# Attention scores in a fused FFN-attention-FFN kernel: one native fp32 product, or three fp32r products of split queries and keys

## The diff under test

The rotated sum goes back into `by_cos`; ScalarE copies it to a high part in fp32r, GpSimd subtracts that to give the low part. Each score product becomes three fp32r products (high by high, high by low, low by high), on the same 64-row halves. The splits stand at fixed places in the queues of ScalarE (`rotated_high`) and GpSimd (`rotated_low`), and the scores of a pair wait for its last low part (`qk_lo_up`). Tiles of early FFN steps move from the old q and k tiles to parts of the value tile v.

```diff
-        qk = [[sb(f"{kind}{i}", [P, T]) for i in range(2)] for kind in "qk"]
+        qk = [[[sb(f"{kind}_{part}{i}", [P, T], F32R) for part in ("hi", "lo")] for i in range(2)] for kind in "qk"]
...
-        early = by_cos + swapped + qk[0] + qk[1]
+        early = by_cos + swapped + [v[:, i, 0:HP, :].rearrange("p h d -> p (h d)") for i in range(KB)]
...
                 def scores(m, group):
                     if group == 0:
-                        pe.wait_ge(rotated_up, 2 * m + 2)
+                        pe.wait_ge(qk_lo_up, 2 * m + 2)
...
                     for j in js:
-                        for e in range(2):
-                            rows = slice(D * e, D * e + D)
-                            last = nc.tensor.matmul(s_bank(m, group, e)[:, S_AT[j]:S_AT[j] + (j + 1) * P],
-                                                    qk[0][m % 2][rows, j * P:(j + 1) * P],
-                                                    qk[1][m % 2][rows, 0:(j + 1) * P],
-                                                    start=False, stop=(j == js[-1]), skip_group_check=True)
-                            if j == js[-1]:
-                                last.then_inc(s_ps, 1)
+                        for i, (a, b) in enumerate(((0, 0), (0, 1), (1, 0))):
+                            for e in range(2):
+                                rows = slice(D * e, D * e + D)
+                                last = nc.tensor.matmul(s_bank(m, group, e)[:, S_AT[j]:S_AT[j] + (j + 1) * P],
+                                                        qk[0][m % 2][a][rows, j * P:(j + 1) * P],
+                                                        qk[1][m % 2][b][rows, 0:(j + 1) * P],
+                                                        start=False, stop=(j == js[-1] and i == 2), skip_group_check=True)
+                                if j == js[-1] and i == 2:
+                                    last.then_inc(s_ps, 1)
...
+                def rotated_high(r):
+                    kind, m = r % 2, r // 2
+                    act.wait_ge(rotated_up, r + 1)
+                    if m > 1:
+                        act.wait_ge(s_ps, 6 * (m - 1))
+                    copy(qk[kind][m % 2][0][:], by_cos[kind][:]).then_inc(qk_hi_up, 1)
+
                 def ffn_step(k, own, layer):
...
+                    if 0 in layer and k - 1 in START_AT:
+                        rotated_high(START_AT.index(k - 1))
...
                     take_unit(m, 0)
+                    if 0 < m < HEAD_PAIRS - 1:
+                        rotated_high(2 * (m + 1) + 1)
                     take_unit(m, 1)
                     if more:
                         exps(m + 1, 0)
...
                     take_unit(m, 3)
                     if more:
                         exps(m + 1, 1)
+                    if m + 2 < HEAD_PAIRS:
+                        rotated_high(2 * (m + 2))
...
+                    if 0 in layer and k - 1 in START_AT:
+                        rotated_low(START_AT.index(k - 1))
...
                     tt(swapped[kind][:], swapped[kind][:], rot[kind][:, T:], ALU.mult).then_inc(sin_up, 1)
                     pool.wait_ge(sin_up, r + 1)
-                    if m > 1:
-                        pool.wait_ge(s_ps, 6 * (m - 1))
-                    tt(qk[kind][m % 2][:], by_cos[kind][:], swapped[kind][:], ALU.add).then_inc(rotated_up, 1)
+                    tt(by_cos[kind][:], by_cos[kind][:], swapped[kind][:], ALU.add).then_inc(rotated_up, 1)
+
+                def rotated_low(r):
+
+                    kind, m = r % 2, r // 2
+                    pool.wait_ge(qk_hi_up, r + 1)
+                    hi, lo = qk[kind][m % 2]
+                    tt(lo[:], by_cos[kind][:], hi[:].bitcast(F32), ALU.subtract).then_inc(qk_lo_up, 1)
...
                 def head_pair(m):
+                    if 0 < m < HEAD_PAIRS - 1:
+                        rotated_low(2 * (m + 1) + 1)
...
                     if m + 2 < HEAD_PAIRS:
                         rotate(2 * (m + 2) + 1)
+                        rotated_low(2 * (m + 2))
...
-                    need(dve, rotated_up, r - 1)
+                    need(dve, qk_lo_up, r - 1)
                     nc.vector.tensor_mul(by_cos[kind][:], qk_ps[:], rot[kind][:, 0:T])
```

More of the change, by code:

```diff
@@ L348, in program @@
         proj_ps, proj_taken, sin_up, rotated_up = sem("proj_ps"), sem("proj_taken"), sem("sin_up"), sem("rotated_up")
+        qk_hi_up, qk_lo_up = sem("qk_hi_up"), sem("qk_lo_up")
         v_ps, v_up = sem("v_ps"), sem("v_up")
```

## The computation

```python
x = x + 0.5 * ffn(layernorm(x))       # 32 experts, top 8 of 2 of 4 groups, and a shared one
x = x + attention(layernorm(x))
x = x + 0.5 * ffn(layernorm(x))
# x: 16 sequences of 512 tokens of 128 values, float32

# attention: 16 heads of 64
q, k = rotary_embedding(q), rotary_embedding(k)
scores = einsum('bqhd,bkhd->bhqk', q, k) / 8
scores = where(tril, scores, -1e9)
out = einsum('bhqk,bkhd->bqhd', softmax(scores), v)
return out.reshape(batch, seq_len, 1024) @ W_out
```

## The kernel as it stood

| | |
|---|---|
| median of 3 runs | 420.48 us (418.16 to 422.45) |
| profiled execution's own time | 420.44 us |
| its span on the slowest core | 418.6 us (cores: 407.5 to 418.6) |
| busy over the span | PE 92%, PEld 57%, DVE 63%, ACT 49%, POOL 42% |
| busy in 190 to 220 us, attention | PE 30.00, DVE 22.29, ACT 19.48, POOL 15.33 us of 30 |
| granted TensorE clock in 190 to 220 us | 1.00 |
| DMA share in 190 to 220 us | 0.08 |

### Profiler output for the unedited kernel

The page is one execution under the profiler, slowest core; times in us unless marked ns, Lnnn a source line. Parts: engine busy times, 40 slices in busy tenths (PEclk is TensorE's granted clock), DMA queues, the critical chain, the costliest instruction groups (busy, mean ns, idle before and its releaser), DMA issues.

```text
span 418.6 us, 5898 instructions; the slowest of 8 cores (407.5 to 418.6 us)
## 1 busy us (share of the span) xinstructions
PE 384.3 (92%) x1893; PEld 239.5 (57%) x1893; DVE 262.5 (63%) x642; ACT 203.6 (49%) x495; POOL 177.6 (42%) x150
## 2 busy tenths in 40 slices
PE   5989899998979999999999999998948999799996
PEld 3543456676635656656665565654516567567773
DVE  1685468559857656667665665766456446985565
ACT  3552112546547646656666465644616344344442
POOL 1238100367563364444444236507300165555551
PEclk9989999999999999999999999999978999999999
DMA  6930000590000000000000000210451000000000
GB/s 148 274 114 2 0 0 2 170 333 0 2 0 0 27 26 27 27 25 14 27 26 19 21 25 27 72 58 0 126 136 43 0 1 2 1 1 27 1 0 27
DMA packets 7278, 19.16 MB, mean 46 GB/s; under 512 B 1648, under 2 KB 2544, under 8 KB 6992
## 3 DMA queue, kind: packets, MB, share of 16 engines
q1 hardware_dynamic: 6096, 15.44, 12.5%
q0 software_dynamic: 432, 3.15, 2.5%
q10 hardware_dynamic: 720, 0.20, 0.2%
HBM read 15.04 MB, written 3.74 MB: 45 GB/s over the span
## 4 chain that ended last, share of the span: by engine, by line
PE 60%; DMA 10%; DVE 10%; POOL 7%; issue 7%; ACT 3%; SPq 2%; DVEq 0%; POOLq 0%; ACTq 0%
PE misc_ps L751 7%; PE gate_or_scores L705 4%; PE out_or_transposed L728 4%; DMA stage<-in_w_ffn 4%; PE up_or_scores L705 4%; PE out_or_transposed L594 4%; PE weights_or_transposed L728 3%; DMA w_split_scratch<-w 3%; PE qk_ps L453 3%; DMA inv_bc<-inv_scratch 3%; PE misc_ps L764 2%; PE weights_or_transposed L585 2%; PE up_or_scores L453 2%; PE up_or_scores L455 2%; PE up_or_scores L454 2%
## 5 line engine op out<-in xcount | busy, mean ns | idle before, releaser
L1065 POOL TENSOR_TENSOR hidden_lo<-hidden,hidden_hi 128x512 fp32r<-128x512 f32 x44 | 58.7, 1334 | 70.4 <-ACT hidden_hi L924 70.1
L918 ACT ACTIVATE hidden<-gate_or_scores 128x512 f32<-128x512 f32 x60 | 35.8, 598 | 78.6 <-PE gate_or_scores L455 65.4
L1369 DVE TENSOR_TENSOR hidden<-hidden,up_or_scores 128x512 f32<-128x512 f32 x60 | 41.0, 684 | 43.1 <-PE up_or_scores L455 36.1
L751 PE MATMUL misc_ps<-e_cols,v 128*64 128x512 f32 (+3 forms) x256 | 40.6, 459 | 8.4 <-DVE stage L1445 4.7
L1141 POOL TENSOR_TENSOR swapped<-swapped,rot_q 128x512 f32<-128x512 f32 x16 | 20.4, 1276 | 65.5 <-DVE swapped L1413 65.5
L1348 DVE TENSOR_TENSOR hidden<-hidden,weights_or_transposed 128x512 f32<-128x512 f32 x57 | 38.8, 681 | 6.4 <-PE weights_or_transposed L585 6.4
L924 ACT CAST hidden_hi<-hidden 128x512 fp32r<-128x512 f32 x51 | 31.2, 613 | 4.1 <-DVE hidden L1348 3.7
L1420 DVE TENSOR_REDUCE neg_max<-gate_or_scores 128x1 f32<-128x256 f32 (+2 forms) x64 | 27.5, 480 | 8.8 <-PE gate_or_scores L705 8.7
L986 ACT COPY e_cols<-out_or_transposed 128x512 f32<-128x512 f32 x32 | 18.8, 588 | 28.4 <-PE out_or_transposed L728 28.4
L751 PEld LDWEIGHTS misc_ps<-e_cols,v 128*64 128x64 f32 x256 | 16.4, 141 | 28.0 <-issue 17.6
L1420 DVE TENSOR_REDUCE neg_max<-up_or_scores 128x1 f32<-128x256 f32 (+2 forms) x64 | 27.5, 480 | 7.4 <-PE up_or_scores L705 7.4
(11 more groups left out here) (218 smaller groups left out, 892.5 us busy)
## 6 DMA issues: line engine op xcount, KB each, us to landing
inv_bc<-inv_scratch SPq DMA_DIRECT2D x32, 128.0 KB, 2.9
stage<-in_w_ffn SPq DMA_DIRECT2D x2, 768.0 KB, 15.2
stage<-in_w_attn SPq DMA_DIRECT2D x3, 512.0 KB, 7.8
w_split_scratch<-w SPq DMA_DIRECT2D x2, 768.0 KB, 13.6
w_split_scratch<-w SPq DMA_DIRECT2D x1, 1536.0 KB, 14.1
w<-w_split_scratch POOLq DMA_DIRECT2D x2, 768.0 KB, 6.4
w<-w_split_scratch POOLq DMA_DIRECT2D x1, 1536.0 KB, 11.7
stage<-in_w_ffn SPq DMA_DIRECT2D x2, 576.0 KB, 11.6
```

Of the source, the lines that this page charges most:

```text
L751: last = nc.tensor.matmul(o_ps[e * D:(e + 1) * D, k * P:T], v[:, k, 2 * hp + e, :], e_cols[e][:, cols], start=(k == 0), stop=(part == 2), ...
L918: nc.scalar.activation(hidden_at(k)[:], gate_ps[k % 2][:], ACT.Silu).then_inc(silu_done, 1)
L1065: tt(lo[:], hidden_at(k)[:], hi[:].bitcast(F32), ALU.subtract).then_inc(lo_up, 1)
L1369: nc.vector.tensor_mul(h[:], h[:], up_bank(k)[:]).then_inc(up_used, 1)
```

## Expected

The prediction took TensorE, busy throughout 190 to 220 us at full clock, to bound the kernel in attention. 420.5 + 39 (waits) - 7 (products) = 452.5, put at 454 us, 8 in 10 between 446 and 470.

## On the chip

The kernel now needs 14.7% more time.

The changed kernel takes 484.3 us in the median against 421.1 for the kernel before on the same chip: a ratio of 1.147 (95% interval 1.142 to 1.153), 62 us slower by the ratio, 63 by the medians. The forecast was 454 us, between 446 and 470. One of the four runs of the changed kernel took 498.8 us, with some cores at a lower clock than in the other three; ratios and intervals leave such slow runs out, here and in the experiments.

A forecast was written before the change was run, and what follows sets the result against it.

The forecast's parts named there:

- That TensorE would wait, and for how long: Attention, head pairs 1 to 14: TensorE idles 2.8 us before scores(m+1, 0) for the key split, 14 times, 39 us.
- That an idle stretch costs its own length: Attention: 39 us of idle TensorE lengthen the kernel by 39 us, as this stretch had no idle time to absorb it.
- The sum: Whole kernel: 420.5 + 39 - 7 = 452.5 us, put at 454 as the narrow groups may gain nothing.
- That the four splits in the first FFN fit in slack: First FFN: splits of the first four tiles fit in the slack of ScalarE and GpSimd, with no time added.
- The products: Attention scores: three fp32r rounds take near 0.85 us against 1.06 native; 0.45 us a pair, 7 us over 16, come off.
- The halves do run side by side in fp32r: Attention scores: both halves overlap in fp32r; if not, about 3.7 us a pair, 15 us more in all, giving 474 us.
- The other side: Attention: key split ready before TensorE needs it, wait vanishes, 7 us come off, 413.5 us; chance of faster 0.03.

## Review

### Why the prediction of 454 us was wrong: the wait was right, its price was not

**The main cause.** The change makes TensorE wait, in 14 of 16 head pairs, for ScalarE's copy of the keys' high part, which stands in ScalarE's queue behind a copy that needs TensorE's last transposes, and then for GpSimd's subtraction. Moving that one copy ahead of the other brought the kernel from 484.3 to 436.6 us, 48 of the 62 us lost. The 48 us have two parts. The wait as such is 28 us: the kernel with TensorE kept busy in the wait took 464.9 us, and the one with the copy moved 436.6. The other 19 us are TensorE's clock: filling the wait with products whose results are not used brought the time from 484.3 to 464.9 us and the granted clock of 160 to 340 us from 0.88 to 1.00.

**That TensorE would wait, and for how long: right.** The prediction put the wait at 2.8 us, 14 times, 39 us, from the order of the queues and the lengths of the copy (0.59), the high part (0.61) and the low part (1.33). The forecast wait was a little long: the trace after shows 14 waits, 35.8 us in all, 2.56 each: 199.02 copy of the unit, 199.50 high part, 200.20 low part, 201.52 TensorE goes on.

**That an idle stretch costs its own length: wrong. This is the step that failed.** The sum took 39 us of idle time as 39 us of loss and every product behind it at full speed. In the trace after, products behind some of the waits run at the lower of the clock's two levels: rounds of 512 columns start 0.43 us apart instead of 0.23, and 280 to 310 us has a clock of 0.67. The profile before had a sign of it. At the end of attention, on core 4, TensorE was busy for 4.81 of 10 us, and the clock of the next 10 us was 0.60 (columns: busy us of PE, PEld, DVE, ACT and POOL, clock, DMA share, GB/s):

```profile
300.00:310.00 10.00, 4.81 (x32) 2.68 (x32) 2.33 (x11) 2.79 (x7) 0.00 (x0) 0.89 0.86 233
310.00:320.00 10.00, 7.76 (x37) 4.62 (x34) 8.44 (x42) 4.62 (x15) 0.40 (x1) 0.60 0.08 27
```

The Trainium skill, "TensorE: Matmul & The Clock Gate", Part 1 (The HAM clock gate), says that the array's clock is gated to 1.2 or 2.4 GHz by how busy the engine has been of late. The traces here agree, with 0.43 us for a round at the one level and 0.23 at the other, and the run with filler products shows that busy work without use restores the clock.

**That the four splits in the first FFN fit in slack: wrong.** The sum put them at nothing. They fit in ScalarE's busy time, but not in its order. Each copy there stood one step behind its projection, ahead of the hidden tile that TensorE needed, and ScalarE stood 3.3 to 4.1 us for GpSimd's rotated sum at three of them. First scores came 7.2 us later on core 7, where the clock fell as well, to 0.83 from 110 to 120 us (before: 1.00). Placed one step later, they cost 4.7 us less (436.6 to 431.9 us). They are not free even then: the first scores still come 3.7 us later than before (mean over the cores, 124.9 against 121.2 us).

**The products: right in kind, gain too large.** The halves do run side by side in fp32r, as forecast: the six products of 512 columns, three on each half, take 0.89 us, where six one behind another at 0.23 us would take 1.4. The Trainium skill, "TensorEngine Tiling (Array Packing)", Performance Considerations, names row tiling by two for a contraction of 64 rows; the trace agrees. But the three groups fell by 0.17, 0.13 and 0.02 us, 0.32 a pair and 5 us in all, not 7. The group with the blocks of 256 and 128 columns gained nothing. With the waits in place even that did not show: native products with the same copies and waits took 483.8 us, the fp32r ones 484.3. With the long wait gone, native products gave a ratio of 1.031 to the kernel before and fp32r ones 1.025, within each other's intervals; the traces lean to a gain of 3.0 us in attention (197.4 against 194.4, mean over the cores).

**The sum over.** The added waits 36 us, the clock 19, the first FFN 7, the products -5: 57 of the 62 us. These overlap and come from different runs (the clock from two kernels' times, the waits and the FFN from one core's trace), so the remaining 5 us are not assigned. Without the clock's 19 us the same terms give 421 + 36 + 7 - 5 = 459 us by estimate, inside the forecast range: it is the clock that took the time out of it. By the traces, in the mean over the eight cores, the first scores come 8.5 us later, attention is 54.3 us longer and what follows it 2.0.

**The other side, as the prediction put it:** ScalarE and GpSimd ready before TensorE needs the split, and 413.5 us. In the kernel so ordered (the key copy ahead of the last exponentials, the FFN splits one step later) TensorE waited 1.3 us in all by the row for the mask product, weight loads included, yet the time was 427.3 us beside 423.8 before, a ratio of 1.011 (1.007 to 1.015). The gain of the products is there: on core 7, ten of the fifteen steps from one pair to the next are 0.1 to 0.3 us shorter (in the middle of attention 10.5 us instead of 10.7). It is eaten up elsewhere, as the traces show and no run tested. The first scores come 4.0 us later (125.2 against 121.2 us, mean over the cores); on core 7 TensorE waits 5.3 us there for GpSimd's low part of the hidden tile, where it was 2.5. One step from pair to pair takes 18.7 us instead of 15.8, with a wait of 3.9 us for ScalarE's exponentials and a clock of 0.66 behind it. And what follows attention takes 2.3 us more, for no reason that was looked into.

### What to carry to other kernels

Before adding an operation to an engine with idle time, read what stands just ahead of it in that engine's queue and what that waits for: here a copy of 0.61 us stood behind one that needed the bottleneck's latest result, and put in front of it the kernel was 48 us faster. Price idle time of TensorE not by its length alone but by the clock it may lose; products that do nothing, put into an unavoidable wait, can show in one run how much that is. Price a cheaper kind of product block by block: here the group of 512 columns fell from 1.06 to 0.89 us, and the one of 256 and 128 columns only from 0.85 to 0.83.

### What the hardware showed that was not expected

- Idle stretches of 2.5 us, one per head pair, were enough to lower the granted clock: in the seven windows of 30 us from 130 to 340 us it was 0.94, 0.89, 0.96, 0.84, 0.96, 0.67 and 0.94. Not each of them did so: behind the wait that ended at 201.5 us it was 1.00 up to 215 us, and behind the next, at 218.2 us, it was 0.54 from 220 to 225 us.
- A kernel with 42 more native products was faster by 19.4 us.
- With the same waits, shorter products went with a lower mean clock (0.932 to 0.934 with fp32r, 0.940 to 0.943 with native products) and the same time.
